# Four of graph 0's eight tiles picked on TensorE instead of three, and the work of graph 1 reordered around it

### What does this kernel compute?

```python
h = jnp.maximum(_layernorm(x, axis=-1), 0.0)
scores = jnp.where(mask, pri, neg_inf)          # mask = adj != 0, pri = -arange(N)
vals, idx = jax.lax.top_k(scores, S)            # S = 25
feats = jax.vmap(lambda x, i: x[i])(X, idx)     # X = h; rows of neighbours
agg = jnp.where(valid, feats, neg_inf).max(axis=2)
agg = jnp.where((degree <= S)[..., None], jnp.maximum(agg, 0.0), agg)
out = jax.nn.relu(jnp.einsum('bnf,fo->bno', jnp.concatenate([X, agg], -1), W) + b)
x = x + out
```

### What was edited?

TensorE picks four tiles of graph 0, and GpSimd gathers four. In `first`, VectorE makes only graph 1's first two pairs of lists ahead of graph 0's norm; the third pair and most of the fourth come behind `norm_rows_B(a, 0)`. TensorE's and ScalarE's parts for the last two tiles of graph 1 follow them there. In `stages` of graph 0 each of graph 1's gathered tiles from the second on is folded and finished one place later (`late`); the last one moves behind the last group of heads, and the first fold of graph 2 moves behind `normalise`. Two waits are added on TensorE so that a PSUM bank is free when it is written. The diff, cut (ScalarE's `evac_agg` calls shift in the same way):

```diff
-PICKED = 3
-PICKED_SLOT = {0: 1, 1: 3, 2: 5}
-FIRST_TILES = (3, 0, 4, 1, 5, 2, 6, 7)
+PICKED = 4
+PICKED_SLOT = {0: 1, 1: 3, 2: 5, 3: 7}
+FIRST_TILES = (4, 0, 5, 1, 6, 2, 7, 3)
...
+                late = 1 if is_first(g) else 0
+
                 def beside_first(jt):
                     if jt == 0:
                         empties_nan(g)
                     elif jt == 1:
-                        if is_first(g):
-                            beside(fold_rows, 1, 0)
                         ahead(stats_A, par)
                     elif jt == 2:
-                        if is_first(g):
-                            beside(fold_rows, 1, 1)
-                        else:
-                            beside(lists, 3, 1 - par, ROUNDS + 2, ROUNDS + 4)
+                        beside(lists, 3, 1 - par, ROUNDS + 2, ROUNDS + 4)
                     elif jt == 3:
                         beside(finish_rows, 0, 1 - par)
-                        if is_first(g):
-                            beside(fold_rows, 1, 2)
-                        else:
-                            beside(lists, 3, 1 - par, ROUNDS + 4)
+                        beside(lists, 3, 1 - par, ROUNDS + 4)
                         ahead(scales_A)
                     elif jt == 4:
-                        beside(fold_rows, 2, 0)
+                        beside(fold_rows, 2 - late, 0)
                     elif jt == 5:
-                        beside(fold_rows, 2, 1)
+                        beside(fold_rows, 2 - late, 1)
                     elif jt == 6:
                         ahead(make_key, 0, ABANK)
                     else:
-                        beside(fold_rows, 2, 2)
+                        beside(fold_rows, 2 - late, 2)
 
                 def beside_second(jt):
-                    if jt == 1:
+                    if jt == 1 and not late:
                         beside(finish_rows, 2, 1 - par)
+                    if late and jt in (3, 5, 7):
+                        beside(fold_rows, 2, (jt - 3) // 2)
                     if jt == 5:
                         ahead(make_key, 2, ABANK)
                     ahead(list_piece, 0, par, jt)
...
-                beside(reduce_rows, 4)
-                beside(finish_rows, 3, 1 - par)
+                beside(reduce_rows, 4 - late)
+                beside(finish_rows, 3 - late, 1 - par)
                 qkv(g)
                 beside(mark_empties, 1 - par)
                 ahead(lists, 1, par, 0, 2)
                 head_max(g, 0, lambda: None)
-                beside(finish_rows, 4, 1 - par)
-                beside(reduce_rows, 5)
-                head_max(g, 1, lambda: beside(finish_rows, 5, 1 - par))
+                beside(finish_rows, 4 - late, 1 - par)
+                beside(reduce_rows, 5 - late)
+                head_max(g, 1, lambda: beside(finish_rows, 5 - late, 1 - par))
                 ahead(lists, 1, par, 2, 4)
                 ahead(make_key, 4, ABANK)
-                beside(reduce_rows, 6)
-                head_max(g, 2, lambda: beside(finish_rows, 6, 1 - par))
+                beside(reduce_rows, 6 - late)
+                head_max(g, 2, lambda: beside(finish_rows, 6 - late, 1 - par))
                 ahead(make_key, 5, ABANK)
-                beside(reduce_rows, 7)
-                head_max(g, 3, lambda: beside(finish_rows, 7, 1 - par))
+                beside(reduce_rows, 7 - late)
+                head_max(g, 3, lambda: beside(finish_rows, 7 - late, 1 - par))
                 ahead(make_key, 6, ABANK)
                 ahead(lists, 1, par, 4)
-                ahead(lists, 2, par)
-                ahead(reduce_rows, 0)
-                ahead(make_key, 7, ABANK)
-                beside(norm_rows_B, 0)
-                ahead(lists, 3, par, 0, ROUNDS + 2)
-                normalise(g)
+                if late:
+                    beside(reduce_rows, T - 1)
+                    ahead(lists, 2, par)
+                    ahead(make_key, 7, ABANK)
+                    beside(finish_rows, T - 1, 1 - par)
+                    beside(norm_rows_B, 0)
+                    ahead(lists, 3, par, 0, ROUNDS + 2)
+                    normalise(g)
+                    ahead(reduce_rows, 0)
+                else:
+                    ahead(lists, 2, par)
+                    ahead(reduce_rows, 0)
+                    ahead(make_key, 7, ABANK)
+                    beside(norm_rows_B, 0)
+                    ahead(lists, 3, par, 0, ROUNDS + 2)
+                    normalise(g)
                 ahead(reduce_rows, 1)
...
-                    g, n_pair, par = (a, sl + 2, 0) if sl < 2 else (n, 0, 1)
+                    g, n_pair, par = (a, sl + 2, 0) if sl < 2 else (n, sl - 2, 1)
...
-                pair(n, 1, 1)
-                pair(n, 2, 1)
-                reduce_rows(a, 2 * PICKED)
-                finish_rows(a, 2 * PICKED, 0)
-                pair(n, 3, 1)
-                reduce_rows(a, T - 1)
-                finish_rows(a, T - 1, 0)
                 mark_empties(a, 0)
                 norm_rows_B(a, 0)
+                pair(n, 2, 1)
+                make_key(n, T - 2, MXB)
+                make_key(n, T - 1, MXB + 1)
+                lists(n, 3, 1, 0, ROUNDS + 2)
...
                     mask_T(g, 2)
+                    pe.wait_ge(key_made.sem, key_made.of(a, T))
                     add_rows(g, 0)
...
-                        ahead(word_T_beside, 7, a, T)
+                        ahead(word_T_beside, 7, a, T - late)
                     if slot == 20:
                         ahead(words, 7, ABANK)
+                    if slot == 28 and late:
+                        beside(agg_T, T - 1, n, T)
+                    if slot == 36 and late:
+                        beside(agg_out, T - 1)
...
-                early_words(n, 4)
-                early_words(n, 5)
-                first_T(a, 2 * PICKED, 2 * PICKED)
-                first_out(a, 2 * PICKED, 2 * PICKED)
-                early_words(n, 6)
-                early_words(n, 7)
-                first_T(a, T - 1, T - 1)
-                first_out(a, T - 1, T - 1)
                 pe.wait_ge(abank_dve.sem, abank_dve.of(a, T))
                 erow_T(a, ABANK)
                 mask_T(a, 0)
+                early_words(n, 6)
+                early_words(n, 7)
```

More of the change, by code:

```diff
@@ L745, in mark_empties @@
                 if is_first(g):
-                    for t0, t1, slots in ((0, 3, slice(1, 6, 2)), (3, 6, slice(0, 6, 2))):
-                        V.tensor_scalar(ecol[:, t0:t1], idx[:, par, slots, 0], float(N), None, ALU.is_equal)
-                    V.tensor_scalar(ecol[:, 6:T], idx[:, par, 6:T, 0], float(N), None, ALU.is_equal).then_inc(ch_mb.sem, 1)
+                    V.tensor_scalar(ecol[:, 0:PICKED], idx[:, par, 1:T:2, 0], float(N), None, ALU.is_equal)
+                    V.tensor_scalar(ecol[:, PICKED:T], idx[:, par, 0:T:2, 0], float(N), None, ALU.is_equal).then_inc(ch_mb.sem, 1)
                     return
@@ L1023, in stages @@
                 apply_low(g, 1)
-                beside(reduce_rows, 3)
+                if not late:
+                    beside(reduce_rows, 3)
                 beside(finish_rows, 1, 1 - par)
@@ L1409, in stages @@
                 add_rows_evac(g, 1)
-                beside(evac_agg, 2)
+                late = 1 if is_first(g) else 0
+                if not late:
+                    beside(evac_agg, 2)
                 add_exp(g, 1, bits_second)
-                beside(evac_agg, 3)
+                beside(evac_agg, 3 - late)
                 apply_high(g, 2)
@@ L1417, in stages @@
                 beside(load_mask, 1)
-                beside(evac_agg, 4)
+                beside(evac_agg, 4 - late)
                 beside(empties_row, MXB + 1)
@@ L1423, in bits_heads @@
                     if half == 3:
-                        beside(evac_agg, t + 1)
+                        beside(evac_agg, t + 1 - late)
                     if half == 6:
@@ L1445, in masks @@
                 def masks(half):
+                    if half == 12 and late:
+                        beside(evac_agg, T - 1)
                     if half == 0:
@@ L1535, in first @@
                     masks(3 * sl, min(3 * sl + 3, T))
[L1536 to L1541, removed]
                 empties_row(a, ABANK)
@@ L1545, in first @@
                 apply_first(a, 1)
+                tile(n, 6)
+                tile(n, 7)
             graphs(act, first, stages)
@@ L2001, in listed @@
                             beside(agg_out, 0)
+                    elif jt == -1 and late:
+                        pe.wait_ge(abank_dve.sem, abank_dve.of(a, 2))
                     elif jt == -1:
@@ L2004, in listed @@
                     if jt == 4 - 2 * q:
-                        ahead(word_T_beside, 2 * q, a, 2 * q + 1)
+                        ahead(word_T_beside, 2 * q, a, 2 * q + 1 - (late and q))
                     if jt == 5 - q:
@@ L2008, in listed @@
                     if jt == 6:
-                        ahead(word_T_beside, 2 * q + 1, a, 2 * q + 1)
```

(20 more changed lines are left out.)

### What did one profiled run look like?

The page is one execution under the profiler, slowest core; times in us unless marked ns, Lnnn a source line. Parts: engine busy times, 40 slices in busy tenths (PEclk is TensorE's granted clock), DMA queues, the critical chain, the costliest instruction groups (busy, mean ns, idle before and its releaser), DMA issues. The chain is left out here.

```text
span 2547.9 us, 44023 instructions
## 1 busy us (share of the span) xinstructions
PE 2217.5 (87%) x13454; PEld 1089.3 (43%) x13454; DVE 2001.0 (79%) x6179; ACT 1253.9 (49%) x1587; POOL 1528.6 (60%) x1534
## 2 busy tenths in 40 slices
PE   5864488989999898979999898989999998989898
PEld 2432363335533563326533563336532563336422
DVE  7886378888888889878888889888888778745663
ACT  6423133674357633674457633673357523572255
POOL 4777776757675777757675776757675776000000
PEclk9986689999999999999999999999999999999999
DMA  6684368546784467545784468545873458110100
GB/s 149 106 109 77 66 76 106 75 113 76 104 94 114 82 76 108 86 103 72 105 94 115 81 75 108 83 105 75 110 97 89 57 51 112 11 58 1 34 18 9
DMA packets 119831, 208.85 MB, mean 82 GB/s; under 512 B 40594, under 2 KB 66324, under 8 KB 119588
## 3 DMA queue, kind: packets, MB, share of 16 engines
q0 software_dynamic: 48800, 100.04, 39.0%
q1 hardware_dynamic: 60804, 71.56, 9.3%
q10 hardware_dynamic: 9984, 34.35, 4.2%
HBM read 171.84 MB, written 8.39 MB: 71 GB/s over the span
## 5 line engine op out<-in xcount | busy, mean ns | idle before, releaser
L500 POOL DMA_INDIRECT rows<-hscr,idx x1525 | 1527.4, 1002 | 642.7 <-issue 509.6
L1347 ACT ACTIVATE U<-ps 128x1024 f32<-128x1024 f32 x512 | 522.0, 1024 | 347.3 <-PE ps L1915 335.5
L924 DVE CUSTOM_DVE_ANT_0 junk<-ps,mb 128x512 bf16<-128x512 f32 x768 | 510.7, 691 | 126.9 <-PE ps L1889 120.4
L1913 PE MATMUL ps<-U 99*128 99x512 bf16 x1024 | 390.5, 381 | 11.7 <-ACT U L1333 7.0
L1915 PE MATMUL ps<-mT,identbig 128*128 128x512 fp8e4 x1024 | 389.1, 380 | 0.0
L1889 PE MATMUL ps<-U 96*128 96x512 bf16 x768 | 292.7, 381 | 20.6 <-DVE mxp L924 9.0
L1926 PE MATMUL ps<-U,vaug 128*17 128x512 f32 x2048 | 270.3, 600 | 37.9 <-ACT U L1347 37.2
L1793 PEld LDWEIGHTS ps<-haug,U 128*128 128x128 f32 x2048 | 271.2, 206 | 3.6
L1793 PE MATMUL ps<-haug,U 128*128 128x131 f32 x2048 | 272.7, 292 | 0.0
L1716 PE MATMUL ps<-identb,onesb 128*128 128x512 bf16 (+1 forms) x1176 | 267.7, 367 | 0.0
L837 DVE SCALAR_TENSOR_TENSOR U<-U,dcs,ps 128x1024 f32<-128x1024 f32 x128 | 163.3, 1277 | 93.6 <-PE ps L1835 84.6
(11 more groups left out here) (226 smaller groups left out, 3011.8 us busy)
## 6 DMA issues: line engine op xcount, KB each, us to landing
adjk<-in_adj SPq DMA_DIRECT2D x64, 512.0 KB
adjm<-in_adj ACTq DMA_DIRECT2D x64, 512.0 KB
rows<-hscr,idx POOLq DMA_INDIRECT x1525
U<-parts SPq DMA_DIRECT2D x744, 32.0 KB
x<-in_x SPq DMA_DIRECT2D x8, 512.0 KB, 4.9
hscr<-hA SPq DMA_DIRECT2D x8, 512.0 KB
out_x<-U SPq DMA_DIRECT2D x8, 512.0 KB
U<-ones SPq DMA_DIRECT2D x64, 6.0 KB
```

Of the source, the lines that this page charges most:

```text
L500: pool.indirect_dma_start(out=rows[:, t % 2, k * C:(k + 1) * C], out_offset=None, in_=hscr[par][:, :], in_offset=bass.IndirectOffsetOnAxis ...
L924: V.tensor_tensor_reduce(out=junk[:, n * HALF:(n + 1) * HALF], in0=ps[:, MXB + n, :], in1=mb[:, t, n * HALF:(n + 1) * HALF], scale=1.0, sc ...
L1347: A.activation(PT3[:, n % 2, 2 * m:2 * m + 2, :], ps[:, 2 * m:2 * m + 2, :], ACT.Exp).then_inc(p_ready.sem, 1)
L1913: M(o, stackk[0:KS, h, k * P:(k + 1) * P], stackq[0:KS, h, ih * HALF:(ih + 1) * HALF], start=True, stop=False)
```

### What were the times without the change?

| what | before |
|---|---|
| time, median of 3 runs | 2539.98 us (2539.09 to 2541.7) |
| the profiled execution, time | 2549.75 us |
| the profiled execution, span | 2547.9 us |
| TensorE busy | 2217.5 us, 87% |
| VectorE busy | 2001.0 us, 79% |
| ScalarE busy | 1253.9 us, 49% |
| GpSimd busy | 1528.6 us, 60% |
| indirect DMAs on GpSimd | 1525, mean 1002 ns, and 509.6 us of issue time between them |
| first indirect DMA starts | 25.55 us |
| first use of the sums of picked tile 1, 2, 3 on VectorE starts | 57.95, 95.54, 141.57 us |
| TensorE busy, 170 to 230 us | 12.9 of 60 us, granted clock 0.50 to 0.51 |
| TensorE busy, 250 to 300 us | 21.8 of 50 us, granted clock 0.67 |
| TensorE busy, 400 to 800 us | 365.8 of 400 us, granted clock 0.97 to 1.00 |

### What did the forecast say?

The prediction took TensorE to bound the kernel from about 400 us on, so only time lost earlier or waits added later count. 45 us less 3, 11 and 3 gave 28 us, so 2512 us, range 2497 to 2530.

### Faster or slower?

The edit hardly moved the run time (-0.45%).

The changed kernel takes 2527.21 us (median of 5 runs, 2523.41 to 2532.82), the kernel before 2539.09 us (5 runs, 2537.43 to 2541.7). The ratio is 0.9955, with a 95% interval of 0.9939 to 0.9970: faster by 0.45%, some 12 us, where 28 us were forecast (2512 us). The profiled execution after took 2527.21 us, its span is 2525.0 us.

A forecast was written before the change was run, and what follows sets the result against it.

The forecast's parts named there:

- Stalls for graph 1's gathers: In graph 0's stage VectorE's three idle waits, 12.46, 22.57 and 6.92 us, would go; 45 us with the slow clock around them.
- the fourth pick and the later folds would do it together: GpSimd gathers one graph 0 tile less, some 32 us, and graph 1's tiles fold one place later; together removing all three waits.
- Graph 0's norm at 212 us, first maxima 3 us later: Fourth pick done about 212 us, for a norm that began at 220.52; lists behind it move maxima from 233.81 to near 237.
- The end of the stage: Graph 0's stage: late last fold delays graph 2's tile 1 gather until about 575 us; 7 us waiting plus 4 us fold.
- perhaps 3 us: Behind the end of graph 0's stage, perhaps 3 us more lost when the next gathers run behind.
- gathers catch up while TensorE sets the pace: Ground, with GpSimd busy 60%, for giving little to late gathers costing 7 us in each of seven stages, ending near 2570 us.

### Why was the prediction right in its direction and wrong in its size?

The forecast was 2512 us, 28 us faster: 45 us of stalls removed, less 3 us for graph 0's maxima, 11 us at the end of the stage and 3 us behind it. Measured were 12 us, less than half.

**Main cause.** Folding graph 1's tiles one place later removed VectorE's stalls for their gathers (12.5, 22.6 and 6.9 us), and that alone reaches the whole gain: with only the later folds, and three tiles picked as before, the kernel took 2526.5 us, against 2527.2 with the whole change. More than half of what was won there was then given back, because VectorE came out of graph 0's two additive layers 48.7 us sooner and GpSimd, which feeds it, did not. The later fold of graph 1's tile 2 freed its buffer at 328.0 us, where 312.2 stood before, and GpSimd began the next gather, of graph 1's tile 4, at 328.7 us, where it had 329.1. The 32 us that the fourth pick spared it had gone in idle times of 4.7, 16.0 and 17.3 us, each for a buffer; the first two are also there with four picks and the old fold places. From 328.7 us on GpSimd issued without a gap, and VectorE, now ahead, waited for graph 2's tiles instead. 13.4 us were lost in the rest of graph 0's stage and 15.5 us in graph 1's.

- **Stalls for graph 1's gathers, 42 us, with the slow clock 45 us: right.** From the first logits of graph 0 to the last of its second additive layer, 125.7 us became 78.2, 47.5 us less. Against a second trace of the kernel before, whose stalls sum to 38.2 us, it is 45.2 us less, and 2.7 of these are VectorE's work that now lies behind these logits.
- **The reason, that the fourth pick and the later folds would do it together: wrong in its first half.** Picking a fourth tile alone, with the folds at the old places, gave 2534.8 us, some 6 us, and left stalls of 20.3 and 6.2 us. The gathers share two row buffers, and GpSimd could use only some 15 of the spared 32 us before it had to wait for one; with the later folds it was idle for longer than it had been spared.
- **Graph 0's norm at 212 us, first maxima 3 us later: off to the safe side.** The norm began at 205.98 and the maxima at 230.98, 2.8 us sooner. The 25 us between the two are as forecast; the fourth pick followed the third by 37.6 us, the short end of the 38 to 46 us that I allowed.
- **The end of the stage, 11 us (4 of fold, 7 of waiting for graph 2's tile 1): the mechanism half right, the size near.** Lost were 13.4 us, and VectorE's busy time there grew by 5.0. I had the gather of graph 2's tile 1 start when the late fold frees its buffer. It started later still, at 492.2 us, when GpSimd had issued all that was ahead of it: with that fold moved 6 us sooner, and the last lists put ahead of the norm, it still started at 492.15, and VectorE waited 10.25 us. A good part of it lies 160 us earlier. With graph 1's tile 2 also folded sooner, beside the first three logits of the second additive layer, GpSimd's gap of 17.3 us at 328 us went to 0.7, the fold of graph 2's tile 1 no longer waited, and graph 1's first logits came 7.4 us sooner. In the time no gain is shown: 2521.0 against 2524.0 us, each 0.993 of the kernel before as measured beside it.
- **What follows in graph 1's stage, "perhaps 3 us": this is the step that failed.** I wrote that gathers catch up while TensorE sets the pace. They did not in that stage: it has 297.3 us from first logits to first logits, against 281.8 and 284.3 in two traces of before, so some 13 to 15.5 us were lost where I had 3. My ground, that GpSimd was busy 60%, is an average over the span; GpSimd had no gap of over 1 us between 328.7 and 654 us. VectorE waited 1.8 and 3.9 us for graph 2's tiles 2 and 3, and TensorE, left idle for 7.3 us at 512 us, still in graph 0's stage, and for 5.2 us at 606 us, worked at a granted clock of 0.80 to 0.89 between 500 and 650 us, where it had 0.93 to 1.00. Of the 15.5 us, 8.7 are the same 1615 matmuls taking longer, at a granted clock of 0.95 in place of 0.99 over the stage, and 6.8 are idle time of TensorE. Two things hold the gather of graph 2's tile 2 there, within some 0.4 us of each other: GpSimd, which had only just issued tile 1, and the first fold of graph 2, which frees the buffer. In a kernel with that fold 7.4 us sooner the gather still began at 525.2 us; in one with GpSimd 9.6 us sooner as well, GpSimd stood idle 7.5 us for the fold. In both the stage took 300.9 us. With the old fold places and four picks VectorE waited for no gather there and the stage took 287.5 us. So, by single traces, the later folds bring most of the loss, but no run took both limits away.

Two points stay open: whether the slower clock in graph 1's stage follows from the waits for gathers alone, and the scatter of some 8 us in graphs 2 to 7, by which a single trace (22.9 us apart here) can differ from the medians (12 us apart).

### What carries over to other kernels?

A consumer moved later gives its producer more time for this item and less for the item two buffers on: before counting a removed stall as gain, follow the buffer's release to the next fill, and on to the end of the producer's queue. Where a producer stands idle for a buffer, freeing more of its time brings nothing further, and the gap returns as a late item far downstream, here a gather that starts 160 us later. When moving the instruction next to a stall changes nothing, look for the last gap in the queue that feeds it.

### What did the runs show of the hardware?

The last indirect DMA of graph 2's tile 1 is shown as ending at 524.73 us after, and VectorE could begin the fold at 527.24; in the kernel whose fold of graph 1's last tile was moved amid the last maxima, the last indirect DMA of that tile is shown as ending at 460.37 and VectorE, waiting for it, began the fold at 467.56. So 2.5 and 7.2 us lie between the end shown on GpSimd and the data's landing. By the Trainium skill, "Perfetto Trace Analysis", section "DMA Instruction — SWDGE (GPSIMD)", the profiler's end of such a DMA is the writing of its last descriptor, and not the end of the data's movement; these rows agree in that the data came later than the end shown.

After 7.32 us of idle time TensorE's two bias matmuls (3x128 by 3x512) took 1.03 us together after; with the last lists put ahead of the norm it had no idle time before them, and they took 0.60 us. The granted clock was 0.50 in the first case (519 to 521 us) and 1.00 in the second (511.6 to 512.3 us), so these are the two clock levels, 1.2 and 2.4 GHz. The Trainium skill, "TensorE: Matmul & The Clock Gate", section "What's actually happening", has the slow state as the default which activity releases; the granted clock of 0.50 behind the idle time agrees.
